# Three places in a fixed order: shift-row transfers, the end of the rank arithmetic, and the scatter pieces of a router

**Trace summary.** One profiled execution on the slowest core, in us unless ns is written; L12 is line 12 of the kernel. 1 busy time (PEld: TensorE's weight loads), 2 busy tenths in 40 slices (PEclk: granted clock), 3 DMA queues, 4 the chain that ended last, 5 costly groups with the idle time before them and its releaser, 6 DMA issues.

```text
span 1767.8 us, 36660 instructions
## 1 busy us (share of the span) xinstructions
PE 1591.5 (90%) x12007; PEld 1272.7 (72%) x12007; DVE 1002.6 (57%) x2345; ACT 923.7 (52%) x2422; POOL 943.3 (53%) x1018
## 2 busy tenths in 40 slices
PE   5999999999999999999999999997662799999996
PEld 5777676676767677676767667665431799999996
DVE  3455566656666666666666566655443555555542
ACT  3554655546465554646555464654221566666652
POOL 3555555455455545545554545554112577777773
PEclk9999999999999999999999999998755899999998
DMA  4112213223121312312131221213212444444322
GB/s 129 53 41 67 79 38 85 71 54 95 34 80 39 84 61 61 95 35 79 39 84 58 56 90 43 70 35 79 87 34 73 135 97 97 97 98 98 51 43 25
DMA packets 131872, 122.44 MB, mean 69 GB/s; under 512 B 32832, under 2 KB 122816, under 8 KB 131776
## 3 DMA queue, kind: packets, MB, share of 16 engines
q1 hardware_dynamic: 115392, 104.33, 20.9%
q0 software_dynamic: 16384, 16.86, 5.8%
HBM read 69.89 MB, written 42.60 MB: 64 GB/s over the span
## 4 chain that ended last, share of the span: by engine, by line
PE 70%; DVE 10%; issue 5%; DMA 5%; SPq 4%; ACT 4%; POOL 1%; DVEq 0%; ACTq 0%; POOLq 0%
PE dense L353 7%; PE dense L554 6%; PE scores L429 6%; PE dense L354 5%; PE dense L355 5%; PE dense L361 5%; PE attn_out L510 5%; SPq L1846 3%; DVE self_neg_max L1214 3%; PE scoresT L490 3%; PE attn_out L528 3%; PE scoresT L473 3%; PE attn_out L353 3%; PE attn_out L354 3%; PE attn_out L355 2%
## 5 line engine op out<-in xcount | busy, mean ns | idle before, releaser
L1667 POOL TENSOR_SCALAR P_rows<-P_rows,rcx 128x256 f32<-128x256 f32 x512 | 464.4, 922 | 269.4 <-DVE rcx L1222 269.4
L900 ACT ACTIVATE P_rows<-scores,neg_max 128x256 f32<-128x256 f32 x512 | 235.4, 472 | 101.2 <-DVE neg_max L1206 101.2
L1206 DVE TENSOR_REDUCE neg_max<-scores 128x2 f32<-128x512 f32 x256 | 164.9, 686 | 148.6 <-PE scores L429 148.5
L1214 DVE TENSOR_REDUCE self_neg_max<-scores 128x2 f32<-128x512 f32 x256 | 164.2, 683 | 84.5 <-PE scores L448 84.0
L924 ACT ACTIVATE PT<-scoresT 128x512 f32<-128x512 f32 x256 | 138.9, 597 | 100.6 <-PE scoresT L490 99.3
L1538 DVE TENSOR_TENSOR Hl<-hid,Hh 128x512 fp32r<-128x512 f32 x128 | 86.0, 692 | 138.4 <-ACT Hh L1082 138.4
L909 ACT ACTIVATE PT<-scoresT 128x512 f32<-128x512 f32 x128 | 77.1, 602 | 163.7 <-PE scoresT L473 163.7
L429 PE MATMUL scores<-KT,QT 64*128 64x256 f32 x1024 | 142.8, 397 | 3.4 <-DVE self_neg_max L1214 1.4
L510 PE MATMUL attn_out<-PT,Vx 128*64 128x256 f32 x1024 | 140.8, 396 | 0.0
L1736 POOL DMA_INDIRECT out_rows<-ys,idx x64 | 113.5, 1774 | 49.6 <-DVE ys L1554 31.7
L473 PE MATMUL scoresT<-ident,P_rows 128*128 128x128 f32 x1024 | 136.5, 276 | 0.9 <-ACT PT L924 0.7
(11 more groups left out here) (246 smaller groups left out, 4469.3 us busy)
## 6 DMA issues: line engine op xcount, KB each, us to landing
self_q<-self_q_rows SPq DMA_DIRECT2D x128, 96.0 KB, 2.2
self_k<-self_k_rows SPq DMA_DIRECT2D x128, 96.0 KB, 2.3
self_q_rows<-q_parts_hi SPq DMA_DIRECT2D x64, 128.0 KB
self_k_rows<-k_parts_hi SPq DMA_DIRECT2D x64, 128.0 KB
w1s<-in_L_ffn_w SPq DMA_DIRECT2D x8, 1024.0 KB, 5.4
w2s<-in_L_ffn_w SPq DMA_DIRECT2D x8, 1024.0 KB, 8.1
xt<-in_x SPq DMA_DIRECT2D x16, 256.0 KB, 2.7
ct<-in_ctx SPq DMA_DIRECT2D x16, 256.0 KB, 2.7
```

The costliest lines, as they stand in the source:

```text
L900: last = act.activation(PN[:, r, s, q, :], bank(Sn[s])[:, q, :], ACT.Exp, bias=nm[:, q, h:h + 1], accum_out=den[:, r, 2 * s + q:2 * s + q ...
L1206: dve.tensor_reduce(nm[:, :, 2 * t + s], bank(Sn[s]), AX_X, ALU.max, negate=True)\
L1214: dve.tensor_reduce(nmy[:, :, HT * (t // 4) + 4 * s + t % 4], bank(Sn[s]), AX_X, ALU.max, negate=True).then_inc(scores_free[s], 1)
L1667: last = pool.tensor_scalar(PN[:, t % 2, s, q, :], PN[:, t % 2, s, q, :], rcx[:, t % 2, 2 * s + q:2 * s + q + 1], None, ALU.mult)
```

**Timings so far.**

| | before |
|---|---|
| median of 3 runs | 1779.08 us |
| the profiled execution: its own time / its span | 1769.53 / 1767.8 us |
| TensorE (PE) busy | 1591.5 us, 90% |
| VectorE (DVE) busy | 1002.6 us, 57% |
| ScalarE (ACT) busy | 923.7 us, 52% |
| GpSimd (POOL) busy | 943.3 us, 53% |
| shares of the chain that ended last | PE 70%, DVE 10%, issue 5%, DMA 5%, SyncE queue 4%, ACT 4% |

**Computes.**

```python
x = x + xattn(layernorm(x), ctx)         # 16 heads of 64, softmax, biases
h = layernorm(x)                         # the block below gets this
a = h + self_attention(layer_norm(h))    # 16 heads of 16, softmax(q k / 4)
n = layer_norm(a)
logits = n @ wr                          # router over all 4096 tokens, 8 experts
top1, top2 = best and second best expert of each token
loc1 = cumsum(one_hot(top1)) - 1         # place in the expert's list, capacity 1024
loc2 = cumsum(one_hot(top2)) - 1 + one_hot(top1).sum(0)
buf[top, loc] = n                        # tokens beyond the capacity are dropped
y = (relu(buf @ w1 + b1) @ w2 + b2) * 0.8
out = x + a + g1 * y[top1, loc1] + g2 * y[top2, loc2]
```

**Modification.** The stores of q and of k become two calls on the SyncE queue, and the transfers of the second half's shift rows are put between them. On VectorE `ranks(i - 3, 2)` goes from behind `y_out_T(i, 2)` to behind `k(i, 3)`, one group of pieces later. On GpSimd each of the two scatter pieces goes behind one more `norm_p`, so that the second piece now stands right ahead of `rs("n2", i - 2)`.

```diff
@@ VectorE, body(i)
                 x_rec(i, 7)
                 y_out_T(i, 2)
-                ranks(i - 3, 2)
                 y_max(i, 1)
 
                 xt_out(i, 6)
                 ynorm(i, 2)
                 x_max(i, 0)
                 k(i, 3)
+                ranks(i - 3, 2)
                 x_rec(i, 0)
@@ GpSimd, body(i)
                 norm_p(i, 7)
+                norm_p(i, 0)
                 scatter(i - 3, 0)
-                norm_p(i, 0)
+                norm_p(i, 1)
                 scatter(i - 3, 1)
-                norm_p(i, 1)
                 rs("n2", i - 2)
@@ SyncE
-            def store_qk(i):
+            def store_qk(i, n):
 
                 if not has(i - 1):
                     return
-                for n, (job, pt, order) in enumerate((("P2q", q_parts, (0, 1, 0)), ("P2k", k_parts, (0, 0, 1)))):
-                    sp.wait_ge(*is_free(job, i))
-                    for t in range(KD):
-                        for k in range(3):
-                            sp.dma_start(...)
+                job, pt, order = (("P2q", q_parts, (0, 1, 0)), ("P2k", k_parts, (0, 0, 1)))[n]
+                sp.wait_ge(*is_free(job, i))
+                for t in range(KD):
+                    for k in range(3):
+                        sp.dma_start(...)
@@ SyncE, body(i)
-                store_qk(i)
+                store_qk(i, 0)
                 place_shifts(i, 1)
+                store_qk(i, 1)
                 place_qk(i, 0)
```

More of the change, by code:

```diff
@@ L1836, in move_held @@
                     sp.dma_start(there[:, :, :], here[:, :, :]).then_inc(moved, 16)
-            def store_qk(i):
+            def store_qk(i, n):
                 if not has(i - 1):
                     return
-                for n, (job, pt, order) in enumerate((("P2q", q_parts, (0, 1, 0)), ("P2k", k_parts, (0, 0, 1)))):
-                    sp.wait_ge(*is_free(job, i))
-                    for t in range(KD):
-                        for k in range(3):
-                            sp.dma_start(qk_d[n].rearrange("(t h) b r q -> t b h r q", t=KD)[t, k],
-                                         pt[order[k]][:, t, :].bitcast(F32)).then_inc(qk_stored[n][t], 16)
+                job, pt, order = (("P2q", q_parts, (0, 1, 0)), ("P2k", k_parts, (0, 0, 1)))[n]
+                sp.wait_ge(*is_free(job, i))
+                for t in range(KD):
+                    for k in range(3):
+                        sp.dma_start(qk_d[n].rearrange("(t h) b r q -> t b h r q", t=KD)[t, k],
+                                     pt[order[k]][:, t, :].bitcast(F32)).then_inc(qk_stored[n][t], 16)
             def place_qk(i, c):
```

**Forecast.** TensorE was taken to set the pace in the batch pipeline, busy for 90% of the span, losing time in a few fixed waits. From 1779 us, 32 for the shift rows and 9 for the ranks came off: 1738 us, range 1723 to 1757.

**After the run.** New time over old: 0.9615, so faster.

The changed kernel takes 1708.85 us (median of 4 runs, 1707.53 to 1709.71) against 1778.38 us beside it: a ratio of 0.9615, with a 95% interval of 0.9599 to 0.963. It is 69.5 us faster.

What follows compares the result with a forecast made beforehand.

Steps and rivals of the forecast that it cites:

- The shift rows: Second score pass, piece 4: TensorE's 34.5 us wait over 15 steps should vanish nearly whole with earlier transfers; counted 32 us.
- The ranks: Five small VectorE operations ahead of the copy piece 7 awaits: moving them saves up to 17 us; 9 us counted.
- the delay that the prediction feared: The five moved VectorE operations stand ahead of the reciprocal releasing GpSimd's next multiplies; hence only 9 us was counted.
- The scatter pieces: On GpSimd, moved into time in which it waits anyway; counted as nothing.
- The sum: Whole kernel: 1779 - 32 - 9 = 1738 us.
- The way to the other side that was named: Wait returns at following heads' exponentials and multiplies; moved VectorE and GpSimd work delays 13 steps about 1 us each: 1792 us; slower 0.03.
- The share of 0.93 on faster: Whole kernel: chance of being faster by over 0.2%; within 0.2% had 0.04, slower 0.03.

**Why the direction was right and the size wrong.**

**The shift rows: right, but only part of the price.** The prediction said that the transfers would leave about 5 us earlier and that the wait behind them would vanish nearly whole. Both came: they went out 1.9 us behind the copy that makes them ready instead of 6.9 us, and the 34.5 us of waiting became none. Put in alone, this part of the change took the kernel from 1777.95 to 1726.01 us, that is 51.9 of the 69.5 us; it is the main cause. It was counted as 32 us.

**The step that failed: a wait was priced at its idle time.** The term for the shift rows was TensorE's idle time alone, 34.5 us counted as 32, and it measured 51.9; the sum had no term for TensorE's clock behind the wait. In the kernel before, the granted clock fell from 1.00 to 0.50 right behind this wait in 7 of the 12 full steps (passes of the batch pipeline) and came back some 4 us later; a step with a wait of 1.96 us and a fall took 78.30 us, one with a wait of 1.54 us and no fall 76.36 us. Against the same steps with the shift rows sent earlier, a step with a fall was longer by 1.6 to 1.8 us more than its wait, one without by its wait to within 0.3 us. With the waits gone, none of the 12 steps shows a fall, and TensorE does the same 12007 multiplies in 11.8 us less. That idleness of TensorE, and not the late rows or the DMA traffic, lowers the clock here was shown by four useless multiplies put into the wait: the rows came as late as before, the clock stayed at 1.00 in all 12 steps, and the kernel was 9.5 us faster for doing more. The page "TensorE: Matmul & The Clock Gate" of the Trainium skill, section "What's actually happening", says that the clock has two levels, 1.2 and 2.4 GHz, and is set by how busy the engine has been; the trace agrees, with 0.50 behind the wait and 1.00 elsewhere in the full steps. By estimate the clock's share of the 69.5 us is 17 to 19 us: 51.9 less the idle 34.5 is 17.4, and the whole gain less both waits (34.5 and 16.2) is 18.8. Some 12 us of it are shown in the traces, 7 falls at 1.6 to 1.8 us each.

**The ranks: the mechanism right, the term half its size.** Moving the ranks' last five operations was to remove a wait of up to 17 us in all; the prediction counted 9, since they now stand ahead of a reciprocal that releases GpSimd. The delay came and cost TensorE nothing. Between the kernel with the shift part alone and the full change lie 17.2 us (1726.01 and 1708.85), 1.3 us for each of 13 steps, which is the 1.29 us wait that was seen in the trace. These 17.2 us hold the scatter pieces' move too, as the ranks were not moved alone with the shift rows early. The five got shorter: before they took from 757.97 to 760.16, 2.19 us, single ones 0.33 to 0.42 us, while GpSimd's multiplies ran beside them; in their new place, where GpSimd is idle, they take from 732.82 to 733.88, 1.06 us, at 0.16 to 0.17 us each. Only about 0.3 us of that falls into time in which the reciprocal would have waited for ScalarE anyway: it starts 0.82 us behind ScalarE's last row sum in the changed kernel, against 0.10 us with the shift part alone. So GpSimd's multiplies do start some 0.7 us later, which is the delay that the prediction feared, but TensorE's wait for their results is the same 0.8 us in 2 times in both kernels.

**The scatter pieces: counted as nothing, and nothing was found.** With the shift rows still late, the ranks moved alone gave 1748.13 us and the ranks with the scatter pieces 1751.45 us. The 3.3 us between them is about what the profiles' different numbers of clock falls (2 and 5 of 12 steps) make. With the wait for the shift rows gone, the scatter pieces' move by itself was not tried.

**The sum.** The two parts of the change, measured one on top of the other, give 51.9 + 17.2 us, where the prediction had 32 + 9. Between the two profiled executions (spans 1767.8 and 1706.6, 61.2 us) the waits give 34.5 + 16.2 us and the busy time 11.8 us, 62.5 us in all. The 8 us between that and the measured 69.5 us come from the profiled execution of before, which with 1769.53 us was faster than the others (1774.46 to 1780.21); other runs of the same kernel had a mean granted clock of 0.944 to 0.951, and the profiled one 0.953. Falls in the other five steps too, at 1.6 to 1.8 us each, would explain 8 to 9 us; this is an estimate and not shown, as no trace of such an execution is at hand, and the slowest execution, at 1785.91 us, would need more than that. The parts do not add up when each is put in alone: 51.9 us for the shift rows and 26.5 us for ranks and scatter make 78.4 us. Presumably both ways of taking idle time from TensorE remove some of the same falls; that is not shown either.

**The way to the other side that was named** (the shift rows' wait comes back at the next dependence) did not happen: the largest of TensorE's waits left in the pipeline is 9.7 us in 9 times, as before the change. The share of 0.93 on faster was justified.

**What to carry to other kernels.**

When TensorE is busy for 90% of the span and waits briefly and regularly, read its granted clock in the few microseconds behind each wait, and compare the lengths of whole steps with and without a fall: a wait of 1.96 us with a fall cost 3.7 us here. In a shared transfer queue a small transfer that somebody waits for goes ahead of bulk stores whose input isn't even ready yet. And try small operations on VectorE where GpSimd isn't working beside them: five of them took 1.06 us there, and 2.19 us beside its multiplies.

**What the runs showed of the hardware.**

- A wait of a given length does not always lower the clock. In the kernel before, waits of 1.54 to 1.77 us and one of 2.31 us went without a fall, and those of 1.93 to 2.07, 2.37 and 2.63 us had one. With the ranks moved and the shift rows still late, several of 2.13 to 2.45 us went without, and others of 1.74 and 1.85 us had one. So the length of the wait alone doesn't decide it; what does stays open.
- The five small VectorE operations took about twice as long beside GpSimd's multiplies (0.33 to 0.42 against 0.16 to 0.17 us), although each reads and writes only 2 to 4 elements per partition. The kernel before shows both, at one place in the program; GpSimd multiplies at the first time and is idle at the second, where the pipeline runs empty:

```profile
759.74 0.42 DVE L1353 CAST slot_u<-L 128x4 uint32<-128x4 f32 x1
...
1347.92 0.17 DVE L1353 CAST slot_u<-L 128x4 uint32<-128x4 f32 x1
```

Single operations escape it: one of the five, at 1220.74 us, took 0.16 us beside the multiplies. The page "SBUF — State Buffer" of the Trainium skill, section "Who interferes with whom", calls the port pair that the two engines share an exclusive lock; the stretch fits that only in part, as the operations were slowed to at most 0.42 us and not held for the 0.92 us of one of GpSimd's multiplies.
